# Eight-deep rings for replicated dt and dtx, a new order of the copies, and the skip term of a selective scan moved to TensorE

### What is the reference?

```python
def step(h, t):
    xt, dtt, Bt, Ct = t
    dA = jnp.exp(dtt[..., None] * A)
    h = h * dA + dtt[..., None] * Bt[:, :, None, :] * xt[..., None]
    y = jnp.einsum('bhpn,bhn->bhp', h, Ct)
    return (h, y)
...
y = ys.transpose(1, 0, 2, 3).reshape(Bsz, L, DI_) + xi * D_skip
y = y * jax.nn.silu(z)
return y @ out_w.T + out_b
```

### What does the change do?

The rings of dt and dtx get an eighth slot each, in two rows of `amps` that the field's matmuls have read by then (hence the wait for all of `s_field` for these slots). The queue now sends a unit's four dt copies, its four dtx copies, and then its C copies. The product of D_skip and xi is no longer added by the gate: four matmuls of a unit with a diagonal matrix `skip` start the accumulation in `y_ps`, and the 16 sums of the unit add to it. The gate is one VectorE multiply of `y_ps` by `zs`, and its one semaphore `yread` takes the place of `gate`.

```diff
-RP, RQ, RW = 7, 7, 4
+RP, RQ, RW = 8, 8, 4
...
-     ("eye", D), ("vocab", 1), ("batch", BATCH)])
+     ("eye", 128), ("vocab", 1), ("batch", BATCH)])
...
-        dx_rep = [amp_rows[:, i, :] for i in range(5)] + [first_rest[:, i, 0:SEQ] for i in range(2)]
+        dx_rep = [amp_rows[:, i, :] for i in range(5)] + [first_rest[:, i, 0:SEQ] for i in range(2)] + [amp_rows[:, 6, :]]
...
-        dt_rep = [xd[:, i, :] for i in range(RD2)] + [xd2[:, i, :] for i in range(RX)]
+        dt_rep = [xd[:, i, :] for i in range(RD2)] + [xd2[:, i, :] for i in range(RX)] + [amp_rows[:, 7, :]]
...
+        skip = sb("skip", [128, 2, 128])
...
+                if k == RP - 1:
+                    sp_.wait_ge(s_field, TILES)
...
-                    sp_.wait_ge(s_field, 10)
+                    sp_.wait_ge(s_field, TILES if k == RQ - 1 else 10)
...
             for v in range(UNITS):
                 k = G * v
-                for g in (0, 1):
+                for g in range(G):
                     spread_dt(k + g)
+                for g in range(G):
                     spread_dtx(k + g)
-                spread_C(k)
-                spread_C(k + 1)
-                for g in (2, 3):
-                    spread_dt(k + g)
-                    spread_dtx(k + g)
-                spread_C(k + 2)
-                spread_C(k + 3)
+                for m in range(M):
+                    spread_C(k + m)
...
-                    pe.wait_ge(S["gate"], v + 1)
+                    pe.wait_ge(S["yread"], v + 1)
...
-                if p == 0 and v >= 1:
-                    pe.wait_ge(S["yread"], v)
+                if p == 0:
+                    if v >= 1:
+                        pe.wait_ge(S["yread"], v)
+                    if v == 0:
+                        pe.wait_ge(S["skip"], 2)
+                    evacuated(pe, "xi", v)
+                    for i in range(G):
+                        here = slice(32 * i, 32 * i + 32)
+                        mm(y_ps[here, :], skip[:, v // BATCH, here], xi[:, v % 3, :], start=True, stop=False, tile_position=(0, 32 * i))
                 if g % 2 == 0:
                     pe.wait_ge(s_hc, c + 2)
-                mm(y_ps[32 * g:32 * g + 32, :], ssum, hc[c % RH], start=m == 0, stop=m == M - 1,
+                mm(y_ps[32 * g:32 * g + 32, :], ssum, hc[c % RH], start=False, stop=m == M - 1,
                    tile_position=(0, 32 * g)).then_inc(s_ysum, 1)
...
+                for d in range(2):
+                    v_.tensor_scalar(skip[:, d, :], constc("eye"), w128c("fb"[d] + "_D_skip"), None, ALU.mult).then_inc(S["skip"], 1)
...
-                    v_.scalar_tensor_tensor(gated[:, 0, :], xi[:, v % 3, :], w128c(D_ + "_D_skip"), y_ps[:, :],
-                                            ALU.mult, ALU.add).then_inc(S["yread"], 1)
-                    ve.wait_ge(S["yread"], v + 1)
-                    v_.tensor_tensor(gated[:, 0, :], gated[:, 0, :], zs[:, v % 3, :], ALU.mult).then_inc(S["gate"], 1)
+                    v_.tensor_tensor(gated[:, 0, :], y_ps[:, :], zs[:, v % 3, :], ALU.mult).then_inc(S["yread"], 1)
...
-                        ac.wait_ge(S["gate"], v - 2)
+                        ac.wait_ge(S["yread"], v - 2)
```

More of the change, by code:

```diff
@@ L364, in evacuated @@
             eng.wait_ge(s_evac[FILL[product, v] % 2], FILL[product, v] // 2 + 1)
-        names = ("rstd1 xn sp_arg sp_abs sp_parts sp_plus sp_back sp_low sp_log dt dtx gate rstd2 sc2 y1n cgelu h1c rstd3 xn3 hx "
-                 "rankbits out last_out bias diag yread outwc").split()
+        names = ("rstd1 xn sp_arg sp_abs sp_parts sp_plus sp_back sp_low sp_log dt dtx rstd2 sc2 y1n cgelu h1c rstd3 xn3 hx "
+                 "rankbits out last_out bias diag skip yread outwc").split()
         S = {n: sem("s_" + n) for n in names}
@@ L770, in later_constants @@
                 for k in range(KD):
-                    last = v_.tensor_scalar(diag[:, k, :], constc("eye")[0:D, :], w64c("conv_w", k), None, ALU.mult)
+                    last = v_.tensor_scalar(diag[:, k, :], constc("eye")[0:D, 0:D], w64c("conv_w", k), None, ALU.mult)
                 last.then_inc(S["diag"], 1)
@@ L1208, in constants @@
     c["centering"] = np.where(r[:, None] < D, np.eye(128, D) - 1.0 / D, 0.0)
-    c["eye"] = np.eye(128, D)
+    c["eye"] = np.eye(128)
     c["vocab"] = r[:, None] % VOCAB
```

### Where does the old version spend its time?

How to read it: one execution, slowest core, us unless ns; L and a number is a source line. 1 busy time by engine, 2 the same in 40 slices (tenths; PEclk the granted TensorE clock), 3 DMA queues, 4 the chain that set the end, 5 groups by cost and what they waited for, 6 DMA issues and landing times.

```text
span 477.8 us, 3720 instructions
## 1 busy us (share of the span) xinstructions
PE 329.9 (69%) x865; PEld 88.8 (19%) x866; DVE 393.4 (82%) x521; ACT 307.1 (64%) x420; POOL 224.8 (47%) x183
## 2 busy tenths in 40 slices
PE   1968169939629969578559669657587577573884
PEld 1422123203102212112102112111112111110121
DVE  4999999997035697699898997988999997998644
ACT  1699918979783577575856757877657527326153
POOL 3000000010040399389497596696797755755510
PEclk9989569977878979889979979888978969876799
DMA  8100000000051606517437246156066065100000
GB/s 274 51 0 0 1 0 1 0 0 1 0 100 35 129 10 132 124 28 147 91 60 147 58 93 144 30 114 140 11 132 132 5 131 108 33 0 0 12 1 22
DMA packets 16502, 29.79 MB, mean 62 GB/s; under 512 B 3232, under 2 KB 3232, under 8 KB 16224
## 3 DMA queue, kind: packets, MB, share of 16 engines
q1 hardware_dynamic: 16480, 29.55, 28.9%
HBM read 3.85 MB, written 0.52 MB: 9 GB/s over the span
## 4 chain that ended last, share of the span: by engine, by line
DVE 49%; issue 14%; PE 11%; DMA 7%; SPq 7%; ACT 7%; POOL 4%; DVEq 0%; POOLq 0%; ACTq 0%
DVE turn L869 19%; DVE turn L888 6%; DVE turn L862 5%; PE bank L671 5%; DVE env L879 5%; DMA amps<-turn 4%; SPq L475 4%; PE bank L565 4%; DVE turn L896 4%; POOL env L1182 2%; PE bank L659 2%; DVE tie L836 2%; DMA ids_sb<-ids 2%; SPq L453 1%; DVE hot L835 1%
## 5 line engine op out<-in xcount | busy, mean ns | idle before, releaser
L869 DVE TENSOR_TENSOR_SCAN turn<-bank,turn 128x512 f32<-128x512 f32 x128 | 154.5, 1207 | 0.9 <-ACT bank L1079 0.9
L1079 ACT ACTIVATE bank<-xd,neg_A 128x512 f32<-128x512 f32 x128 | 86.5, 685 | 85.5 <-DVE turn L869 84.0
L1182 POOL TENSOR_TENSOR env<-turn,env 128x512 f32<-128x512 f32 x64 | 80.7, 1268 | 22.0 <-DVE turn L869 14.7
L671 PE MATMUL bank<-env,amps 128*64 128x512 f32 x128 | 63.1, 653 | 29.0 <-DVE env L879 16.0
L862 DVE TENSOR_TENSOR turn<-bank,amps 128x512 f32<-128x512 f32 x96 | 64.0, 667 | 19.8 <-DMA amps<-turn 15.6
L1182 POOL TENSOR_TENSOR turn<-turn,amps 128x512 f32<-128x512 f32 x32 | 40.6, 1268 | 68.1 <-DVE turn L869 53.6
L659 PE MATMUL bank<-env,const_sb 128*32 128x512 f32 x128 | 40.8, 756 | 24.5 <-POOL env L1182 24.4
L879 DVE TENSOR_TENSOR env<-env,turn 128x2048 f32<-128x2048 f32 x16 | 35.6, 2284 | 23.5 <-ACT turn L964 23.5
L648 PE MATMUL bank<-hid,const_sb 128*128 128x512 f32 x64 | 42.8, 760 | 14.1 <-DVE turn L862 14.1
L1141 POOL TENSOR_TENSOR xn<-hot,first_split 64x512 f32<-64x512 f32 x4 | 5.0, 1260 | 95.4 <-ACT first_split L992 95.4
L659 PE MATMUL bank<-turn,const_sb 128*32 128x512 f32 x128 | 36.9, 658 | 16.2 <-POOL turn L1182 11.3
(11 more groups left out here) (152 smaller groups left out, 468.6 us busy)
## 6 DMA issues: line engine op xcount, KB each, us to landing
xd<-turn SPq DMA_DIRECT2D x32, 256.0 KB, 4.0
amps<-turn SPq DMA_DIRECT2D x24, 256.0 KB, 5.0
env<-hid SPq DMA_DIRECT2D x96, 64.0 KB, 2.0
amps<-hid SPq DMA_DIRECT2D x32, 64.0 KB, 2.5
first_rest<-turn SPq DMA_DIRECT2D x8, 256.0 KB, 4.9
ids_sb<-ids SPq DMA_DIRECT2D x1, 1024.0 KB, 7.3
pos_sb<-pos SPq DMA_DIRECT2D x1, 1024.0 KB, 12.2
w_sb<-w SPq DMA_DIRECT2D x1, 750.0 KB, 10.0
```

The lines of the kernel that those rows point to most:

```text
L671: last = mm(field_ps[b % 2][0:D, :], amps[:, j, s, :], env[:, j % RE, s, :], start=t == 0 and s == 0, stop=t == ST - 1 and s == SCALES - 1)
L869: v_.tensor_tensor_scan(state[c % RS], decay[c % RD][:, :], drive[c % RC], 0.0, ALU.mult, ALU.add).then_inc(s_state, 1)
L1079: act(decay[c % RD][:, :], dt_rep[k % RP], ACT.Exp, scale=neg_A[:, v // BATCH, p:p + 1]).then_inc(s_decay, 1)
L1182: tt(hc[c % RH], state[c % RS], c_rep[k % RW], ALU.mult).then_inc(s_hc, 1)
```

### How fast was the old version?

| what | before |
| --- | --- |
| time, median of 3 runs (lowest to highest) | 479.28 us (478.5 to 480.33) |
| the profiled execution's own time | 479.62 us |
| its span | 477.8 us |
| VectorE (DVE) busy | 393.4 us, 82% |
| TensorE (PE) busy | 329.9 us, 69% |
| ScalarE (ACT) busy | 307.1 us, 64% |
| GpSimd (POOL) busy | 224.8 us, 47% |
| DMA | 29.79 MB |

### What did the forecast say?

VectorE was taken to set the pace: 479.3 us less 19 from earlier copies and 9 from the shorter gate, with nothing charged for TensorE's matmuls, gave about 451 us, 8 times in 10 between 445 and 461.

### What happened to the run time?

The kernel now needs 4.4% less time.

The changed kernel took 458.9 us (median of 4 runs, 455.4 to 460.17) against 479.8 us for the kernel before in the same runs: a ratio of 0.9555, 95% interval 0.9494 to 0.9615. The forecast was 451 us, in a range of 445 to 461.

The account below looks back on a forecast made before the run.

Parts of the forecast that it names:

- the first term: Replicated dtx copies in the eight units: sending them earlier returns some 19 of VectorE's 22.6 us of waits.
- The last dtx copy was to leave early enough: SyncE's queue in one unit: last dtx copy leaves near 217, not 225.30, with copies at about 0.7 us each.
- The copies were to give back 19 of the 22.6 us: VectorE's 13 first-drive waits for dtx: some 19 of 22.6 us return; in the last units other waits replace them.
- What the forecast took off for the last units: VectorE in the last units: other waits take the copy waits' place, so some 19 of 22.6 us return.
- The gate was to give 9 us: VectorE's gate: one 0.67 us multiply replaces two operations of 1.9 us; 1.25 us a unit, 10 over eight, counted 9.
- The eighth ring slot was to keep the last copy from waiting: Rings of dt and dtx: the eighth slot keeps a unit's last dtx copy from waiting for the previous unit.
- TensorE's extra matmuls were to cost 24 us of its time and nothing of the kernel's: TensorE behind the gate: 32 more matmuls at about 0.76 us, 3 us a unit, absorbed by its idle time.

### Why was the prediction right, and which term was too large?

The main cause of the gain is the order of the copies. In the old order the last copy of replicated dtx of a unit (one of the eight scans, 0 to 7) left the queue behind eight copies of C, and VectorE, which sets the pace, stood still 22.6 us for such copies. With the new order alone the kernel took 464.75 us against 480.63; with the rings of eight alone 479.68. The second cause is the gate: alone it brought 471.55 us. The whole change took 458.9 us, 20.9 less than the kernel before, where the forecast had 28: 19 from the copies and 9 from the gate. The mechanism was right; the first term was too large, and the result lies near the upper end of the range.

- **The last dtx copy was to leave early enough: right.** In unit 2 the eight large copies of dt and dtx left in 8.9 us, 1.1 us each where the forecast had 0.7, and the last was still out 7.3 us before the unit's first scan, in place of 2.4.
- **The copies were to give back 19 of the 22.6 us: too large.** They gave 14.6 (480.63 to 466.01 with the new order and rings, old gate). From unit 1's first scan to unit 7's the forecast nearly held: there VectorE had waited 10.7 us for copies (22.6 less 11.9), and the stretch got 9.6 us shorter. What the forecast took off for the last units is seen there too: in units 4 to 6, 2.8 us of waits gave 1.3 back. Most of the missing part is in unit 0 and its hand-over, where 11.9 us of the waits lay (5.43 + 0.98 + 5.50). From the first drive to unit 1's first scan the kernel before took 42.5 us, the changed one 37.6: only 4.9 came back. The prediction took all gaps on copies as one kind and looked for new waits in the last units; it did not ask what else the first unit waits for. It is the passage from the field: TensorE makes the last two field tiles until 162.2 us, only then the next unit's input projections, and ScalarE's read of the last tile and its work on those projections stand in its program between the decays (the scans' factors) that VectorE needs. VectorE's waits for the decay rose from 0.9 to 8.6 us, 6.5 of them in unit 0, and unit 1's first drive waits 1.44 us for its dtx copy, which now leaves behind four dt copies.
- **What of the passage was tried.** With ScalarE's read of the last field tile moved behind two decays the kernel took 459.68 us, and a wait of 4.33 us appeared two scans later. With the projections moved ahead of the last two field tiles as well, and the read one decay later still, unit 0 went from 35.8 to 32.5 us and the kernel took 456.7, in an interval that overlaps the changed kernel's. So the passage bounds the first unit; how much of it is TensorE's way through the field tiles and how much ScalarE's order of work is not shown, as the work on the projections was never moved on ScalarE alone.
- **The gate was to give 9 us: right.** Alone it gave 9.1 (480.63 to 471.55). On top of the new copies the medians give 7.1 (466.01 to 458.9) and the profiles 7.8 (spans of 464.1 and 456.3): in unit 4 only 0.2 us was left, as the wait for a decay behind ScalarE's other work rose there from 0.88 to 1.89 us.
- **The eighth ring slot was to keep the last copy from waiting: not needed.** With seven slots the changed kernel took 458.41 us. The queue then waited 25.0 us for slots, within time that it had to spare.
- **TensorE's extra matmuls were to cost 24 us of its time and nothing of the kernel's: the second half was right.** They took 8.5 us, and issued three times, 22.3 us, with the kernel at 460.13. The estimate multiplied a mean duration by a count, which fails where matmuls overlap: in the row that it read, 128 records of 756 ns made 40.8 us of busy time and not 97.
- **Partly open:** the first drive came 2.1 us later in the changed kernel's profile (152.32 to 154.39), which is part of what is missing of the span. 0.9 us of this is in two matmul records that come before the scans, each time behind 1.16 us of idle TensorE: 1.07 us at a granted clock of 1.00 (2.4 GHz) in the kernel before, 1.97 us at 0.50 (1.2 GHz) in the changed one. TensorE's timelines, before and after:

```profile
133.69 1.07 PE L565 MATMUL bank<-hot,const_sb 128*64 128x512 f32 x2 [1.16 <-ACT hot L989]
```

```profile
135.10 1.97 PE L564 MATMUL bank<-hot,const_sb 128*64 128x512 f32 x2 [1.16 <-ACT hot L994]
```

  In the profiles of all eight runs here that have both the new order and rings of eight they took 1.97 us, in the five others 1.07, so this part is not scatter; why the clock had fallen by then stays open. The rest is there before any copy or skip matmul: ScalarE's envelope for the seventh field tile is already 1.4 us late (69.37 to 70.79), and over all 13 profiles it starts between 69.22 and 70.79 with no such division, so that is taken as scatter.

### What carries over to other kernels?

In a queue that runs in program order, put the copies that the pacing engine needs first ahead of those that have slack, and look there before making a ring deeper. Do not count waits of one kind as one sum: ask of each stretch, above all where one stage passes into the next, what the engine would wait for next if this wait were gone. An operation taken off the pacing engine pays in full only where that engine has no other wait in the same unit.

### What did the runs show of the hardware?

- Four matmuls of 32 columns each, at four column positions, ran nearly side by side: their eight records, two to a matmul, of 605 ns each took 1.07 us together. TensorE's timeline of the changed kernel:

```profile
227.66 1.07 PE L662 MATMUL bank<-env,skip 128*32 128x512 f32 x8
```

  The Trainium skill, "TensorE: Matmul & The Clock Gate", Part 3 on packing small matmuls, states that matmuls at different column tiles run concurrently; the trace agrees.
- The old gate's second operation on VectorE, a multiply with both operands in SBUF, took 0.69 to 1.23 us in the kernel before (mean 1.12 of eight): 1.22 or 1.23 us in the six units where a GpSimd multiply had 0.67 or 0.68 us still to run, 0.90 us where one had 0.35 us to run, and 0.69 us where none ran. In the first two cases it ended 0.55 us after GpSimd's. The one that started at 234.93 and took 1.23 us ran beside the GpSimd multiply of the first row; the second row is the one with none beside it (timelines of the kernel before):

```profile
234.33 1.28 POOL L1182 TENSOR_TENSOR turn<-turn,amps 128x512 f32<-128x512 f32 x1 [0.44 <-DVE turn L869]
453.10 0.69 DVE L805 TENSOR_TENSOR env<-env 128x512 f32<-128x512 f32 x1
```

  With one operand in PSUM it took 0.69 us beside the same GpSimd multiply (timelines of the kernel with the new copies and the old gate through PSUM):

```profile
225.25 1.27 POOL L1180 TENSOR_TENSOR turn<-turn,amps 128x512 f32<-128x512 f32 x1 [0.44 <-DVE turn L867]
225.86 0.69 DVE L803 TENSOR_TENSOR env<-bank,env 128x512 f32<-128x512 f32 x1
```

  The Trainium skill, "SBUF — State Buffer", "Who interferes with whom", states that a VectorE instruction with two SBUF inputs contends with a GpSimd instruction that reads SBUF; these durations agree.
